# Attention on one core: a finished block's output store placed ahead of the loads of the next head's query rows in the sync engine's order

## The chip, the cores and the metric

The kernel runs on one core of a Trainium2 chip. The metric is the device time of one execution in microseconds. The engines are named as in the profile: PE (TensorE, matmuls), PEld (its weight loads), DVE (VectorE), ACT (ScalarE), POOL (GpSimd) and SP (SyncE, which issues most of the DMAs). Each engine runs its own list of instructions in order and waits on semaphores.

## The reference

A transformer layer on a 48 x 48 image of 384 channels (S = 2304 tokens): layer norm, multi-head attention with 12 heads of 32 channels and a decomposed relative position bias, a residual, a second layer norm, and a mixture of 8 experts of which each token uses two, with a residual. The change lies in the attention:

```python
attn = jnp.einsum('bqd,bkd->bqk', q * scale, k)
rel_h = jnp.einsum('bhwc,hkc->bhwk', qr, Rh)
rel_w = jnp.einsum('bhwc,wkc->bhwk', qr, Rw)
bias = (rel_h[..., :, None] + rel_w[..., None, :]).reshape(B * nh, S, S)
attn = jax.nn.softmax(attn + bias, axis=-1)
out = jnp.einsum('bqk,bkd->bqd', attn, v)
```

## The kernel before

Five phases follow each other: the projection to q, k, v; the position terms; the attention; the output projection with the gates; the experts. The change touches `phase_attention` alone.

**Units and blocks.** A head's 2304 queries are cut into 3 blocks of 768 (`QBLOCKS`, b = 0, 1, 2), its 2304 keys into 18 tiles of 128. One unit is one key tile against one block; 18 units make a block, 54 a head. For each unit PE computes the scores into PSUM (`scores`, L762 and L765, the bias folded in as extra rows of the operands), ACT takes two exponentials of them (`exps`: p_hi L849, p_f L855), DVE or POOL forms their difference p_lo (`low`, L608; POOL has every third unit), and PE multiplies both by the values (`pv`, L775) into `ps_o`. Scores run three units ahead of pv. In the same loop PE computes one more product for the row maxima of the head after (`half`, L751, operands `query_hi` and `key_hi`), 12 units behind: the first for head h+2 stands in unit k = 12 of head h+1 and waits there for `hi_in`.

**The end of a block.** After a block's last pv, ACT and DVE copy `ps_o` to `o_t` (L866, L913; two buffers). `store` on SP then waits for both copies (L660) and issues two DMAs: rows 0 to 31 to `o_d` (L661, 96 KB) and the sums (L662, 3 KB). The rows 32 to 63 of `o_t` are added to `o_d` by POOL with an accumulating DMA (`joined`, L721). `joined` waits until the store of L661 has landed (`high_out`), and stands in POOL's list between two `low`s: at unit 8 of a block in the count of POOL's own units, for the block before.

**SP's order.** `rest(h, par)` writes the order out by hand: `load_kv` (keys' lower rows and values of head h+1, 3 DMAs, 1161 KB), then for each block `load_rest` (the bias and lower query rows of head h+1, block b, into `query_rest[b]`, 4 DMAs, L642 to L645, 2160 KB, six copies of each row but the last DMA's) after a wait for the scores of block b, `store`, and for b < 2 `load_max` (the negated row maxima, by way of DRAM: L652, then L654 when that has landed). After the three blocks come `load_hi` (`key_hi` and `query_hi` of head h+2, L623 to L625, 1440 KB, for h < 10) and `load_max` of block 2. All of SP's DMAs use one queue. `rest` runs 11 times; the three stores of head 11 stand behind it.

Of the kernel before, what the change touches and what calls it, by code (L numbers as in the profile page):

```python
# [523 lines left out]
def phase_attention(nc, qk_hi_d, qk_lo_d, rel_hi_d, rel_lo_d, v_d, m_d, o_d, sums_d, key_hi0, key_rest0, room):  # L524
# [11 lines left out]
    with ExitStack() as ctx:  # L536
# [82 lines left out]
        def _(sp):  # L619
            def load_hi(h, par):  # L620
                rows = bass.ds(h * HD, HD)
                krows = bass.ds(C + h * HD, HD)
                sp.dma_start(key_hi[par][0:HD, :].bitcast(F32), qk_hi_d[krows, :]).then_inc(hi_in[par], 16)  # L623
                sp.dma_start(query_hi[par][0:HD, :].bitcast(F32), qk_hi_d[rows, :]).then_inc(hi_in[par], 16)
                sp.dma_start(query_hi[par][HD:P, :].bitcast(F32), rel_hi_d[bass.ds(h, 1), :, :].rearrange("a r n -> (a r) n")).then_inc(hi_in[par], 16)  # L625

            def load_kv(h, par):
                krows = bass.ds(C + h * HD, HD)
                sp.dma_start(key_rest[par][0:HD, :].bitcast(F32), qk_hi_d[krows, :]).then_inc(kv_in[par], 16)
                sp.dma_start(key_rest[par][HD:2 * HD, :].bitcast(F32), qk_lo_d[krows, :]).then_inc(kv_in[par], 16)  # L630
                sp.dma_start(val[par][:].bitcast(F32).rearrange("p t w -> p (t w)"), v_d[bass.ds(h, 1), :, :].rearrange("a p n -> (a p) n")).then_inc(kv_in[par], 16)

            def load_rest(h, b):

                rows = bass.ds(h * HD, HD)
                dst = query_rest[b]
                cols = slice(b * QB, (b + 1) * QB)

                def shared(src):
                    return src.rearrange("r (a n) -> r a n", a=1).broadcast_to([src.shape[0], VARIANTS, QB])  # L640
                rel = rel_lo_d[bass.ds(h, 1), :, cols].rearrange("a r n -> (a r) n")
                sp.dma_start(dst[0:HD, :, :].bitcast(F32), shared(qk_lo_d[rows, cols])).then_inc(rest_in[b], 16)  # L642
                sp.dma_start(dst[HD:2 * HD, :, :].bitcast(F32), shared(qk_hi_d[rows, cols])).then_inc(rest_in[b], 16)
                sp.dma_start(dst[2 * HD:2 * HD + SIDE, :, :].bitcast(F32), shared(rel[0:SIDE, :])).then_inc(rest_in[b], 16)
                sp.dma_start(dst[2 * HD + SIDE:TOP - 1, :, :].bitcast(F32),  # L645
                             rel[SIDE:2 * SIDE, :].rearrange("(v r) n -> r v n", r=VROWS)).then_inc(rest_in[b], 16)

            def load_max(h, b):

                row = m_d[bass.ds(h, 1), b * QB:(b + 1) * QB]  # L650
                sp.wait_ge(negt_ok, QBLOCKS * h + b + 1)
                sp.dma_start(row.rearrange("a (t p) -> (a t) p", p=P), neg_mt[b][:].bitcast(F32)).then_inc(m_out, 16)  # L652
                sp.wait_ge(m_out, 16 * (QBLOCKS * h + b + 1))
                sp.dma_start(query_rest[b][TOP - 1:TOP, :, :].bitcast(F32),  # L654
                             row.rearrange("r (a n) -> r a n", a=1).broadcast_to([1, VARIANTS, QB])).then_inc(rest_in[b], 16)

            def store(h, par, b):
                g = (QBLOCKS * par + b) % 2
                sp.wait_ge(acc_a, QBLOCKS * h + b + 2)
                sp.wait_ge(acc_d, QBLOCKS * h + b + 2)  # L660
                sp.dma_start(o_d[bass.ds(h * HD, HD), b * QB:(b + 1) * QB], o_t[g][0:HD, :, :].rearrange("r c n -> r (c n)")).then_inc(high_out[g], 16)  # L661
                sp.dma_start(sums_d[bass.ds(h, 1), b * QB:(b + 1) * QB],  # L662
                             o_t[g][VW - 1:VW, :, :].rearrange("r c n -> r (c n)")).then_inc(ot_out[g], 16)

            def rest(h, par):
                sp.wait_ge(pv_ok, UNITS * h + RING)
                load_kv(h + 1, 1 - par)
                for b in range(QBLOCKS):

                    sp.wait_ge(s_ok, UNITS * h + TILES * (b + 1))  # L670
                    load_rest(h + 1, b)
                    store(h, par, b)
                    if b < 2:
                        load_max(h + 1, b)
                if h < HEADS - 2:
                    sp.wait_ge(s_ok, UNITS * (h + 1) + LEAD)
                    load_hi(h + 2, par)
                load_max(h + 1, 2)
# [12 lines left out]
            for h in range(loop_heads):  # L691
                rest(h, h % 2)
            rest(HEADS - 2, 0)

            for g in range(2):
# [1194 lines left out]
```

## Time and profile before

| | |
|---|---|
| runs | 2271.68, 2275.77, 2276.74 us (median 2275.77) |
| profiled execution: time / span | 2276.39 / 2274.7 us |
| phases before the attention's loop (0 to 291.7 us) | PE busy 188.36 us, PEclk 0.74 |
| attention (291.7 to 1450 us) | PE busy 1141.27 of 1158.30 us, PEclk 1.00 |
| projection, gates, experts (1450 to 2274.7 us) | PE busy 726.69 of 824.70 us, PEclk 0.92 |

Busy times are those of instructions; PEclk is the granted clock of TensorE as a share of full speed. Below, the turn of a block is the start of PE's first score matmul (L762) of the loop's units 0, 18 and 36 of a head; in the trace the turns are found from the one place where two matmuls of L751 stand together just ahead of it. A block's interval runs from one turn to the next.

### The profile page before, as it was taken

The page shows a single profiled execution, that of the slowest core. Times are in us where ns is not written, and L with a number is a line of the kernel's source. Part 1 is how long each engine was busy: PE and PEld are TensorE (multiplying, and loading weights), DVE is VectorE, ACT ScalarE, POOL GpSimd, SP SyncE. Part 2 cuts the span into 40 slices and gives each one's busy share as a digit, 9 for nine tenths or more (in the row PEclk, how much of TensorE's full clock was granted, in tenths as well). Part 3 has the DMA queues.
Part 4 walks back from the last instruction along what each step waited for, and adds up shares of the span by engine and source line. Part 5 has one row for each costly group of instructions (what it writes and reads, how often), then busy time and mean ns, then how long its engine had stood idle before and what let it go on. Part 6 is the DMA issues. An engine that isn't in the chain of part 4 may idle for free. (4 is left out here: it accounts for less than half of the span.)

```text
span 2274.7 us, 34244 instructions
## 1 busy us (share of the span) xinstructions
PE 2056.3 (90%) x11132; PEld 1798.3 (79%) x11132; DVE 1435.9 (63%) x2321; ACT 1483.6 (65%) x2533; POOL 923.9 (41%) x621
## 2 busy tenths in 40 slices
PE   6955589999999999999999999674799999999998
PEld 6932278888888888888888888462688888989997
DVE  5665669999999999999999996386333443120000
ACT  3354078888888888888888889412255555555554
POOL 0061323333333333333333334380555665565553
PEclk9955789999999999999999999787699999999999
DMA  6698934565446555564565544322433443211111
GB/s 211 219 252 273 179 82 75 115 109 107 94 87 132 88 112 92 108 126 78 106 113 106 101 78 100 107 110 86 160 80 107 142 123 101 46 40 29 29 29 15
DMA packets 92823, 247.02 MB, mean 109 GB/s; under 512 B 10169, under 2 KB 44441, under 8 KB 88421
## 3 DMA queue, kind: packets, MB, share of 16 engines
q1 hardware_dynamic: 81024, 223.57, 41.2%
q0 software_dynamic: 10672, 20.46, 5.4%
q8 instruction: 101, 1.65, 0.3%
q10 hardware_dynamic: 960, 0.80, 0.1%
q14 instruction: 66, 0.53, 0.1%
HBM read 179.27 MB, written 65.52 MB: 108 GB/s over the span
## 5 line engine op out<-in xcount | busy, mean ns | idle before, releaser
L896 DVE TENSOR_REDUCE mx<-ps_m 128x1 f32<-128x384 f32 x1212 | 642.4, 553 | 100.5 <-PE ps_m L751 95.2
L608 POOL TENSOR_TENSOR p_lo<-p_f,p_hi 128x768 fp32r<-128x768 f32 x216 | 403.1, 1866 | 715.5 <-ACT p_f L855 715.5
L849 ACT ACTIVATE p_hi<-ps_s 128x768 fp32r<-128x768 f32 x648 | 529.1, 817 | 135.5 <-PE ps_s L765 132.1
L855 ACT ACTIVATE p_f<-ps_s 128x768 f32<-128x768 f32 x648 | 525.8, 811 | 13.2 <-POOL p_lo L608 13.2
L751 PE MATMUL ps_m<-key_hi,query_hi 128*128 128x384 f32 x1240 | 419.7, 345 | 43.5 <-DMA query_hi<-rel_hi_d 30.9
L608 DVE TENSOR_TENSOR p_lo<-p_f,p_hi 128x768 fp32r<-128x768 f32 x432 | 427.5, 990 | 39.5 <-ACT p_f L855 38.5
L762 PE MATMUL ps_s<-query_hi,key_hi 128*128 128x384 f32 x1296 | 338.1, 342 | 12.5 <-DMA query_rest<-m_d 10.4
L775 PE MATMUL ps_o<-p_hi,val 128*65 128x384 f32 x1296 | 331.4, 337 | 5.2 <-POOL p_lo L608 5.0
L765 PE MATMUL ps_s<-query_rest,key_rest 121*128 121x384 f32 x1296 | 331.8, 337 | 0.0
L775 PE MATMUL ps_o<-p_lo,val 128*65 128x384 f32 x1296 | 331.2, 337 | 0.0
L751 PEld LDWEIGHTS ps_m<-key_hi,query_hi 128*128 128x128 f32 x1240 | 232.2, 189 | 89.2 <-DMA query_hi<-rel_hi_d 31.2
L1670 POOL TENSOR_TENSOR h_lo<-h_f,h_hi 128x512 fp32r<-128x512 f32 x129 | 185.7, 1440 | 258.4 <-ACT h_hi L1798 256.1
L1782 ACT COPY z_sb<-ps_z 128x512 f32<-128x512 f32 x129 | 75.8, 588 | 265.4 <-PE ps_z L1724 265.4
L762 PEld LDWEIGHTS ps_s<-query_hi,key_hi 128*128 128x128 f32 x1296 | 231.4, 189 | 21.9 <-issue 11.4
L765 PEld LDWEIGHTS ps_s<-query_rest,key_rest 121*128 121x128 f32 x1296 | 238.0, 189 | 0.0
L1724 PE MATMUL ps_z<-w_ring,xg_hi 128*128 x774 | 223.8, 397 | 4.8 <-POOL xg_lo L1666 4.8
L1745 PE MATMUL ps_o<-w_ring,h_hi 128*128 x1032 | 214.7, 350 | 11.6 <-POOL h_lo L1670 11.6
L775 PEld LDWEIGHTS ps_o<-p_lo,val 128*65 128x65 f32 x1296 | 175.2, 135 | 50.6
L775 PEld LDWEIGHTS ps_o<-p_hi,val 128*65 128x65 f32 x1296 | 175.9, 136 | 33.4 <-POOL p_lo L608 8.5
L1745 PEld LDWEIGHTS ps_o<-w_ring,h_hi 128*128 128x128 f32 x1032 | 175.4, 188 | 15.4 <-issue 15.2
L1724 PEld LDWEIGHTS ps_z<-w_ring,xg_hi 128*128 128x128 f32 x774 | 144.6, 189 | 29.0 <-issue 5.2
L1792 ACT ACTIVATE h_f<-ps_h,b_sb 128x128 f32<-128x128 f32 x516 | 147.8, 370 | 6.7 <-issue 1.2
(247 smaller groups left out, 2242.7 us busy)
## 6 DMA issues: line engine op xcount, KB each, us to landing
query_rest<-rel_lo_d SPq DMA_DIRECT2D x36, 864.0 KB
query_rest<-qk_lo_d SPq DMA_DIRECT2D x36, 576.0 KB
query_rest<-qk_hi_d SPq DMA_DIRECT2D x36, 576.0 KB
query_hi<-rel_hi_d SPq DMA_DIRECT2D x12, 864.0 KB, 17.0
w_raw__19867<-w_u SPq DMA_DIRECT2D x12, 768.0 KB, 5.3
w_raw__19868<-w_u SPq DMA_DIRECT2D x12, 768.0 KB, 4.6
w_raw__19869<-w_u SPq DMA_DIRECT2D x12, 768.0 KB, 4.4
w_raw__19870<-w_u SPq DMA_DIRECT2D x12, 768.0 KB, 4.4
```

The costliest lines, as they stand in the source:

```text
L608: engine.tensor_tensor(p_lo[r][:], p_f[idx % 2], p_hi[r][:].bitcast(F32), ALU.subtract).then_inc(lo_done(0, idx)[0], 1)
L751: pe.matmul(ps[:, c, 0:TB], query_hi[tp][:, tile], key_hi[tp][:, keys], start=True, stop=True).then_inc(mm_ok, 1)
L762: pe.matmul(ps_s[:, bank + c, 0:TB], key_hi[par][:, j * P:(j + 1) * P], query_hi[par][:, b * QB + c * TB:b * QB + (c + 1) * TB], start=Tru ...
L765: last = pe.matmul(ps_s[:, bank + c, 0:TB], key_rest[par][:, j * P:(j + 1) * P], query_rest[b][:, j // 3, c * TB:(c + 1) * TB], start=Fals ...
L775: last = pe.matmul(ps_o[0:VW, c, 0:TB], val[par][:, j, :], part[r][:, c, :], start=(j == 0 and part is p_hi), stop=(j == TILES - 1 and par ...
L849: act.activation(p_hi[r][:], ps_s[:, bank:bank + 2, 0:TB], ACT.Exp).then_inc(hi_ok, 1)
L855: act.activation(p_f[idx % 2], ps_s[:, bank:bank + 2, 0:TB], ACT.Exp).then_inc(f_ok, 1)
L896: dve.tensor_reduce(mx[s // TILES][:, s // 3 % 6, col:col + 1], ps_m[:, c, 0:TB], AX.X, ALU.max).then_inc(mx_ok, 1)
L1670: pool.tensor_tensor(h_lo[u % H_RING][:], h_f[u % 2][:], h_hi[u % H_RING][:].bitcast(F32), ALU.subtract).then_inc(hlo_ok, 1)
L1724: last = pe.matmul(ps_z[:, u % 2, :], v[s % 2][:, k, :], moe.ring[:, cols], start=(n == 0), stop=(n == 8))
L1745: last = pe.matmul(ps_o[:, s % 2, 0:C], v[u % H_RING][:, b, :], moe.ring[:, cols], start=(c == 0 and n == 0), stop=(c == CHUNKS - 1 and n ...
L1792: last = act.activation(h_f[u % 2][:, b, :], ps_h[:, u % 2, b, :], ACT.Gelu, bias=bias)
```

## The change

`store` moves up in the loop over the blocks, from behind `load_rest` to ahead of it and of the wait that `load_rest` has:

```diff
                 load_kv(h + 1, 1 - par)
                 for b in range(QBLOCKS):
 
+                    store(h, par, b)
                     sp.wait_ge(s_ok, UNITS * h + TILES * (b + 1))
                     load_rest(h + 1, b)
-                    store(h, par, b)
                     if b < 2:
                         load_max(h + 1, b)
```

No other engine's list changes. On SP, at a head's block 0, the list before ran from `load_kv` (L629 to L631) through `load_rest` to the store:

```order
L629 DMA key_rest<-qk_hi_d 32x2304 [waits pv_ok]
L630 DMA key_rest<-qk_lo_d 32x2304
L631 DMA val<-v_d 128x1170
L642 DMA query_rest<-qk_lo_d 32x6x768 [waits s_ok]
L643 DMA query_rest<-qk_hi_d 32x6x768
L644 DMA query_rest<-rel_lo_d 48x6x768
L645 DMA query_rest<-rel_lo_d 8x6x768
L661 DMA o_d<-o_t 32x768 [waits acc_d,acc_a]
L662 DMA sums_d<-o_t 1x768
```

The same place with the change:

```order
L629 DMA key_rest<-qk_hi_d 32x2304 [waits pv_ok]
L630 DMA key_rest<-qk_lo_d 32x2304
L631 DMA val<-v_d 128x1170
L661 DMA o_d<-o_t 32x768 [waits acc_d,acc_a]
L662 DMA sums_d<-o_t 1x768
L642 DMA query_rest<-qk_lo_d 32x6x768 [waits s_ok]
L643 DMA query_rest<-qk_hi_d 32x6x768
L644 DMA query_rest<-rel_lo_d 48x6x768
L645 DMA query_rest<-rel_lo_d 8x6x768
```

The store with its wait for the two copies now has only `load_kv` between itself and the `load_max` before; the four loads stand behind that wait.

At a head's block 2, SP before ran from the four loads through the store to `load_hi` (L623 to L625):

```order
L642 DMA query_rest<-qk_lo_d 32x6x768 [waits s_ok]
L643 DMA query_rest<-qk_hi_d 32x6x768
L644 DMA query_rest<-rel_lo_d 48x6x768
L645 DMA query_rest<-rel_lo_d 8x6x768
L661 DMA o_d<-o_t 32x768 [waits acc_d,acc_a]
L662 DMA sums_d<-o_t 1x768
L623 DMA key_hi<-qk_hi_d 32x2304 [waits s_ok]
L624 DMA query_hi<-qk_hi_d 32x2304
L625 DMA query_hi<-rel_hi_d 96x2304
```

With the change it is:

```order
L661 DMA o_d<-o_t 32x768 [waits acc_d,acc_a]
L662 DMA sums_d<-o_t 1x768
L642 DMA query_rest<-qk_lo_d 32x6x768 [waits s_ok]
L643 DMA query_rest<-qk_hi_d 32x6x768
L644 DMA query_rest<-rel_lo_d 48x6x768
L645 DMA query_rest<-rel_lo_d 8x6x768
L623 DMA key_hi<-qk_hi_d 32x2304 [waits s_ok]
L624 DMA query_hi<-qk_hi_d 32x2304
L625 DMA query_hi<-rel_hi_d 96x2304
```

The four loads now stand directly ahead of `load_hi`, behind the store's wait. Block 1 has the same exchange, with a `load_max` behind it.

## Rows read from the trace of the kernel before

**Rows 1.** Page, part 1: busy time, share of the span, instructions.

```profile
PE 2056.3 (90%) x11132; PEld 1798.3 (79%) x11132; DVE 1435.9 (63%) x2321; ACT 1483.6 (65%) x2533; POOL 923.9 (41%) x621
```

**Rows 2.** Windows, the 11 intervals after a block 0: length, busy (count), clock, DMA.

```profile
...
623.08:656.94 33.86, 32.41 (x183) 28.40 (x182) 30.94 (x50) 27.81 (x39) 12.02 (x7) 1.00 0.56 106
721.07:753.30 32.23, 32.04 (x182) 28.44 (x182) 29.26 (x50) 27.79 (x39) 12.07 (x7) 1.00 0.55 112
...
sum 364.53, PE 355.54 PEld 312.46 DVE 332.14 ACT 305.84 POOL 132.74; mean PE 32.32 PEld 28.41 DVE 30.19 ACT 27.80 POOL 12.07
```

**Rows 3.** Windows, the 21 other intervals between turns, 363.64 to 1368.07 us.

```profile
...
461.09:493.10 32.01, 31.82 (x183) 28.55 (x182) 29.07 (x50) 27.81 (x39) 11.83 (x7) 1.00 0.40 65
...
688.97:721.07 32.10, 31.91 (x182) 28.58 (x182) 29.06 (x50) 27.80 (x39) 11.80 (x7) 1.00 0.64 125
...
sum 673.39, PE 669.37 PEld 599.94 DVE 610.39 ACT 583.85 POOL 248.11; mean PE 31.87 PEld 28.57 DVE 29.07 ACT 27.80 POOL 11.81
```

**Rows 4.** Waits of POOL, 330 to 1380 us: total, times, longest.

```profile
POOL o_d L721 <- DMA o_d<-o_t: 52.6, 13, 5.4
```

**Rows 5.** Timeline of POOL, 630 to 650 us: start, duration, instruction, [idle before <- releaser].

```profile
634.83 1.84 POOL L608 TENSOR_TENSOR p_lo<-p_f,p_hi 128x768 fp32r<-128x768 f32 x1 [3.39 <-ACT p_f L855]
642.03 0.78 POOL L721 DMA_DIRECT2D o_d<-o_t  x1 [5.36 <-DMA o_d<-o_t]
```

**Rows 6.** Timeline of POOL, 730 to 740 us.

```profile
...
738.35 0.78 POOL L721 DMA_DIRECT2D o_d<-o_t  x1 [3.67 <-DMA o_d<-o_t]
...
```

**Rows 7.** Timeline of PE, 641 to 647 us.

```profile
...
644.73 0.57 PE L775 MATMUL ps_o<-p_hi,val 128*65 128x384 f32 x2 [0.89 <-POOL p_lo L608]
...
```

**Rows 8.** Timeline of SP at a block 0, 617 to 625 us.

```profile
...
621.28 0.43 SPq L642 DMA_DIRECT2D query_rest<-qk_lo_d  x1
...
623.80 0.68 SPq L661 DMA_DIRECT2D o_d<-o_t  x1
...
```

**Rows 9.** Source view of L661, 330 to 1380 us: time to landing.

```profile
DMA to landing us min/median/max: 12.8/13.3/18.5
```

**Rows 10.** Source view of L631 (`val`), 330 to 1380 us: time to landing.

```profile
DMA to landing us min/median/max: 7.3/8.0/9.1
```

**Rows 11.** Timeline of SP at a block 2, 683 to 692 us.

```profile
...
685.75 0.43 SPq L642 DMA_DIRECT2D query_rest<-qk_lo_d  x1
...
688.99 0.32 SPq L661 DMA_DIRECT2D o_d<-o_t  x1
...
689.67 0.30 SPq L623 DMA_DIRECT2D key_hi<-qk_hi_d  x1
...
690.48 0.42 SPq L625 DMA_DIRECT2D query_hi<-rel_hi_d  x1
```

**Rows 12.** Source view of L625, all ten of `rest`: time to landing.

```profile
DMA to landing us min/median/max: 16.4/17.1/18.7
```

**Rows 13.** Timeline of PE, 710.9 to 711.3 us.

```profile
...
711.14 0.34 PE L751 MATMUL ps_m<-key_hi,query_hi 128*128 128x384 f32 x1
```

**Rows 14.** DMA view, issues of 588 to 594 us: KB, us to landing.

```profile
query_hi<-rel_hi_d SPq DMA_DIRECT2D x1, 864.0 KB, 17.9
```

**Rows 15.** DMA view, issues of 1268 to 1274 us.

```profile
query_hi<-rel_hi_d SPq DMA_DIRECT2D x1, 864.0 KB, 18.1
```

**Rows 16.** Timeline of SP, 488 to 496 us.

```profile
...
491.54 0.44 SPq L642 DMA_DIRECT2D query_rest<-qk_lo_d  x1
...
495.04 0.42 SPq L625 DMA_DIRECT2D query_hi<-rel_hi_d  x1
```

**Rows 17.** Windows behind a block 2: columns as in the first windows above.

```profile
695.00:698.00 3.00, 3.00 (x19) 2.69 (x18) 2.46 (x5) 2.52 (x4) 1.86 (x1) 1.00 1.05 145
...
707.50:711.00 3.50, 3.50 (x22) 3.19 (x22) 3.18 (x6) 3.04 (x5) 0.30 (x1) 1.00 0.00 0
```

**Rows 18.** Waits of SP, 330 to 1380 us.

```profile
SPq L652 <- ACT neg_mt L851: 830.2, 32, 27.9
...
SPq L660 <- DVE o_t L913: 27.6, 21, 1.4
```

## The prediction

> **What bounds the kernel now.** I read the page first: PE is busy for 90% of the span, more than any other engine [rows 1]. The change lies in the attention, so I cut that stage into its blocks and asked which ones are longer than the others. The reader is to see two kinds. The 21 intervals that follow a block 1 or 2 take 673.39 us together, 32.07 each, with PE busy for 31.87 [rows 3]: PE is the bound there, at granted clock 1.00, which is 2.4 GHz. The 11 intervals that follow a block 0 take 364.53 us, 33.14 each, and they differ among themselves, from 32.23 to 33.86 [rows 2]. Something other than PE ends last in them, by 364.53 - 11 x 32.07 = 11.8 us in all.
>
> POOL's waits name it: `joined` (L721) waits for the store's DMA, 52.6 us in 13 waits [rows 4]. Two of the 13, together 2.2 us, stand in other intervals and lengthen nothing; the other 11 hold 50.4 us. One of them, step by step: POOL ends a p_lo at 636.67, stands at the join until 642.03 (5.36 us) and only then goes on to its next p_lo [rows 5]; PE, which needs that p_lo, stands for 0.89 us at 644.73 [rows 7], and once more, shorter, behind DVE. POOL has idle time of its own, 3.39 us ahead of a p_lo [rows 5], so a short wait is hidden: the smallest of the 11, 3.67 us [rows 6], stands in the interval of 32.23. With 3.5 us hidden in each, 50.4 - 11 x 3.5 = 11.9, the same amount by another way.
>
> The store is late because of what is ahead of it in the queue. Behind `load_kv`, SP issues `load_rest` from 621.28 and the store at 623.80 [rows 8]; it lands 18 us later, just ahead of the join's 642.03 [rows 5], near the longest of all stores, 18.5 us [rows 9]. After a block 1 or 2 the store also stands behind `load_rest`, but not behind `load_kv`, and lands in about 13 us, the median [rows 9], in time for the join.
>
> **The change part by part.**
>
> *Instructions.* None is added or removed; the same DMAs are issued in another order.
>
> *The store at block 0 (11 times).* At block 2 SP stands at the store until the copies are done, and issues it 0.02 us after the turn at 688.97 [rows 3, 11]. At block 0 the turn is at 623.08 [rows 2]. So SP gets to it at about 623.1 instead of 623.80. Ahead of it in the queue is `load_kv` alone. Its last part lands after 7.3 to 9.1 us [rows 10], here, issued half a microsecond ahead of `load_rest`, by 629.9 at the latest; I put the store's landing at 629 to 630. POOL asks for it at 636.67 [rows 5]. All 11 waits fall away with 6 us in hand. **Gain 11.8 us**; at least 364.53 - 11 x 32.23 = 10.0 if the interval of the shortest wait is the true floor, at most 364.53 - 11 x 32.01 = 12.4 with the shortest interval of all [rows 2, 3].
>
> *The loads behind the store's wait.* At block 0 `load_rest` moves from 621.28 to about 623.8, at blocks 1 and 2 from 685.75 to where `load_hi` stood, 689.67, so 3.92 us later [rows 11]. What is queued behind it on SP is `load_max` after blocks 0 and 1. It waits 830.2 us in 32 times for ACT anyway, 26 us on average [rows 18], which covers the delay; PE reads `query_rest` later still, since it waits for that same `load_max`. Cost nothing; without this cover it would be 2.5 to 3.9 us a block. The wait at L660 itself is 27.6 us in 21 waits of at most 1.4 [rows 18] and does not grow, since the copies come when they came.
>
> *`load_hi` after block 2 (10 times).* Here the cover is thin. The last of its DMAs is issued 4.73 us after the first `load_rest` and lands 17.0 us later [rows 11, 12], 21.7 us after that first load. The DMA engines have no pause in this: share 1.05 in the middle, zero after 707.5 [rows 17]. The seven loads are one backlog, so moving its start by 3.92 moves its end nearly as much. The store's 99 KB of 3699 KB no longer lie in it: 99/3699 x 21.7 = 0.6, I take 0.5. New landing: 689.67 + 21.7 - 0.5 = 710.9. PE needs it at 711.14, for the first L751 of the head after [rows 13], that is 21.5 us after the new first load. So the typical head escapes by 0.2 us, and a head whose loads took over 22.0 us before (21.5 + 0.5) would stall. Over the ten the time from first load to last landing ran from 21.2 to 22.8. Three are above 22.0: 4.73 + 17.9 = 22.6 [rows 14], 4.73 + 18.1 = 22.8 [rows 15], and 3.50 + 18.7 = 22.2, where SP was late [rows 12, 16]. Their stalls are 0.7 + 0.8 + 0.2 = 1.7, and PE's restart costs some 0.2 each: in the interval of 33.86, with its two stops, PE's busy time is 32.41 against 31.87 [rows 2, 3], 0.27 a stop. **Loss 2.3 us.** From below it is 0 (the backlog may shrink by more than the store); from above, with no credit for the store, eight of the ten land late, 4.7 + 8 x 0.2 = 6.3, and if every head were like the slowest, 10 x (0.8 + 0.2) = 10.
>
> The Trainium skill (DMA: Bandwidth & Descriptors, Anatomy of one DMA) fits a DMA as about 2.0 us plus bytes over 436 GB/s, measured for DMAs issued by GpSimd. By that, as an estimate, the 3.69 MB of the seven loads would be in after 10.5 us, the loss would be nothing and the time 2264.0, inside the own range of the forecast below. The rows show 21.7 us and 145 GB/s in the middle of it, so I go by the rows.
>
> *Sum.* -11.8 + 2.3 = -9.5 us. The profiled execution took 2276.39 us, 0.6 above the median of the runs, 2275.77. Against its own time that gives 2266.9, against the median **2266.3 us**, 0.42% less. About 0.2% (4.5 us) is what a measurement of this kernel can tell from no change.
>
> **The rivals.**
>
> *`load_hi` becomes the bound (slower).* The first L751 of each head waits for `query_hi`, and PE, the bound, stands there ten times. Against it: only three of ten heads are over the edge, by under 1 us. For it: the edge is 0.2 us from the typical head, and the backlog holds a stretch with DMA share above 1 at only 145 GB/s [rows 17]. If the seven loads, now issued without a pause, all ran at that rate, 3.69 MB would take 25.4 us: 3.9 late, 39 us over ten heads, and 2276 - 11.8 + 39 = 2303. It outweighs the gain when the landing is on average 1.2 us beyond the need, and passes +0.2% at 1.6, where the slowest of the ten stands 0.8 beyond. The Trainium skill (DMA: Bandwidth & Descriptors, Rules for kernel authors) advises to issue a DMA early and wait for it late; this change issues 3600 KB later for the sake of 99, and by that rule it would lose. The rows grant that it loses, but only what is beyond the slack. Chance 6%.
>
> *The two cancel (no change).* Landings 0.5 to 1.2 us beyond the need on all ten heads cost 7 to 14 us with the restart: 2271 to 2278. Chance 11%.
>
> *The store stays late (the change does not do what it says).* The queue ahead still holds `load_kv`, and if the store landed over 14 us after its issue, POOL would wait on. Then nothing is gained and the loss stays: 2278. Against it: `val`, directly ahead of it, lands in 9.1 us at most [rows 10]. Chance 3%.
>
> **How the numbers follow.** The forecast has the remaining 80%. Its own range: gain 12.4 with loss 0, to gain 10.0 with loss 6.3, so 2263.4 to 2272.1. The runs before spread from 4.1 below their median to 1.0 above, and the second rival starts at 2271; the range is 2262 to 2274. Faster by over 0.2% (below 2271.2) is the forecast and a little less: 0.80. Within 0.2% takes the second and third rivals: 0.14. Slower: 0.06.
>
> **What would show it.** The 11 intervals after a block 0 at 32.0 to 32.2 us, and no wait of L721 for `o_d` in them; the store at block 0 landing in 5 to 8 us; the first L642 at block 2 issued 0.7 us after the turn; `query_hi` landing 21 to 22.3 us after it; PE waits for `query_hi` in about three heads, under 1 us each. It would be wrong if such waits stood in all ten heads, above 1 us; if PE waited for `query_rest`; or if POOL's waits had gone and the intervals stayed long.

## Result

The changed kernel takes 2271.93 us (median of 22 runs, 2267.60 to 2275.46), the kernel before 2275.81 (22 runs): ratio 0.9982, 95% interval 0.9976 to 0.9989, so 2.5 to 5.5 us less where 9.5 were forecast. Its profiled execution took 2271.55 us, with a span of 2269.8. The time lies in the stated range of 2262 to 2274, at 5.6 us above the forecast of 2266.3; the gain is well short of the one that was forecast.

The half of the gain at block 0 came out whole. Windows of the changed kernel, the intervals that follow a block 0 (columns as in [rows 2]):

```profile
...
618.68:650.69 32.01, 31.82 (x182) 28.56 (x182) 29.07 (x50) 27.79 (x39) 11.77 (x7) 1.00 0.48 97
716.00:748.10 32.10, 31.91 (x183) 28.57 (x182) 29.06 (x50) 27.77 (x39) 11.79 (x7) 1.00 0.47 95
...
sum 352.72, PE 350.60 PEld 314.25 DVE 319.69 ACT 305.55 POOL 129.78; mean PE 31.87 PEld 28.57 DVE 29.06 ACT 27.78 POOL 11.80
```

The 11 intervals now sum to 352.72 us instead of 364.53 [rows 2], 32.07 each, exactly the floor of [rows 3]: 11.8 us gained. POOL's waits from 330 to 1380 us are down to one row, and no wait for `o_d` is among them, where [rows 4] had 52.6 us:

```profile
POOL p_lo L608 <- ACT p_f L855: 670.9, 196, 5.4
```

The same windows after a block 2, ten of them, tell where it went:

```profile
...
488.23:522.00 33.77, 32.18 (x183) 28.52 (x182) 29.17 (x50) 27.77 (x39) 11.74 (x7) 1.00 0.68 133
...
682.73:716.00 33.27, 32.14 (x183) 28.49 (x182) 29.16 (x50) 27.77 (x39) 11.76 (x7) 1.00 0.68 136
...
sum 329.04, PE 321.19 PEld 285.07 DVE 291.69 ACT 277.73 POOL 117.56; mean PE 32.12 PEld 28.51 DVE 29.17 ACT 27.77 POOL 11.76
```

Before, these ten summed to 320.66 us; now they are 8.4 us longer. PE's waits over the same time name the reason, a wait that the kernel before did not have there:

```profile
PE ps_m L751 <- DVE mx L896: 6.2, 32, 0.2
PE ps_m L751 <- DMA query_hi<-rel_hi_d: 5.8, 9, 1.4
```

One of the nine, on PE's timeline, at the place of [rows 13]:

```profile
...
705.99 0.44 PE L751 MATMUL ps_m<-key_hi,query_hi 128*128 128x384 f32 x1 [0.93 <-DMA query_hi<-rel_hi_d]
...
```

SP's timeline at that block 2, as in [rows 11], shows the store first, the four loads from 683.44 and `load_hi` behind them:

```profile
682.75 0.33 SPq L661 DMA_DIRECT2D o_d<-o_t  x1
...
683.44 0.32 SPq L642 DMA_DIRECT2D query_rest<-qk_lo_d  x1
...
685.70 0.57 SPq L623 DMA_DIRECT2D key_hi<-qk_hi_d  x1
...
686.77 0.55 SPq L625 DMA_DIRECT2D query_hi<-rel_hi_d  x1
```

The ten landings of L625, after their issue, against [rows 12]:

```profile
DMA to landing us min/median/max: 17.3/19.4/20.2
```

And those of the stores, against [rows 9], without the first one, which took 5.3 us. At block 0 they now land 3.4 to 5.3 us after their issue, otherwise mostly in under 2:

```profile
DMA to landing us min/median/max: 1.7/1.8/4.5
```

From the first turn to the last the loop took 1037.92 us before and 1034.55 after: -11.8 + 8.4 = -3.4. The 8.4 is what one profile shows; a second profile of the same kernel, in the next section, has 11.3.

### The profile page after: what moved, and what is told of

It is laid out like the page before. It is cut to its first block and busy times, and to the rows that moved or that the text cites. A ratio compares the mean times of both kernels' runs of the same rounds, so it can differ in the third digit from the quotient of the medians.

```text
span 2269.8 us, 34244 instructions
## 1 busy us (share of the span) xinstructions
PE 2056.3 (91%) x11132; PEld 1801.0 (79%) x11132; DVE 1423.4 (63%) x2321; ACT 1481.7 (65%) x2533; POOL 919.2 (40%) x621
## 5 line engine op out<-in xcount | busy, mean ns | idle before, releaser
L608 POOL TENSOR_TENSOR p_lo<-p_f,p_hi 128x768 fp32r<-128x768 f32 x216 | 398.1, 1843 | 767.8 <-ACT p_f L855 767.8
L751 PE MATMUL ps_m<-key_hi,query_hi 128*128 128x384 f32 x1240 | 419.4, 345 | 44.5 <-DMA query_hi<-rel_hi_d 35.7
L608 DVE TENSOR_TENSOR p_lo<-p_f,p_hi 128x768 fp32r<-128x768 f32 x432 | 414.2, 959 | 37.5 <-ACT p_f L855 36.4
L751 PEld LDWEIGHTS ps_m<-key_hi,query_hi 128*128 128x128 f32 x1240 | 232.5, 189 | 89.0 <-DMA query_hi<-rel_hi_d 39.3
```

The lines of the kernel that those rows point to most:

```text
L608: engine.tensor_tensor(p_lo[r][:], p_f[idx % 2], p_hi[r][:].bitcast(F32), ALU.subtract).then_inc(lo_done(0, idx)[0], 1)
L751: pe.matmul(ps[:, c, 0:TB], query_hi[tp][:, tile], key_hi[tp][:, keys], start=True, stop=True).then_inc(mm_ok, 1)
```

## Experiments

Theory A: the gain at block 0 is whole, and the late `load_hi` takes most of it back. Rivals B and C: the gain is smaller outside the profile, or the late `load_rest` itself costs. Two further theories are on why `load_hi` was later than forecast: D, that POOL's join, which now meets the loads sooner, holds them up; E, that the store never took time of the loads, so that moving it out saved none. A stand, below, is a time in which PE has to wait.

**Block 0 alone.**

```diff
-                    store(h, par, b)
+                    if b == 0:
+                        store(h, par, b)
                     sp.wait_ge(s_ok, UNITS * h + TILES * (b + 1))
                     load_rest(h + 1, b)
+                    if b > 0:
+                        store(h, par, b)
```

> The store goes ahead of the loads at block 0 alone; blocks 1 and 2 keep the old order. Theory A (the gain at block 0 is whole, and the late load_hi after block 2 took most of it back): the 11 intervals after a block 0 at 32.1 us, no PE wait for query_hi, the loop 11 to 12 us shorter than before, ratio to before about 0.995. Theory B (the gain of the missing POOL waits is itself smaller without the profiler, and load_hi explains little): ratio stays near that of the whole change, 0.998.

2261.80 us, ratio 0.9939 (0.9924 to 0.9953). The loop is 11.8 us shorter than before. Windows after a block 0 and after a block 2, their sums:

```profile
sum 352.71, PE 350.58 PEld 314.25 DVE 319.57 ACT 305.53 POOL 129.84; mean PE 31.87 PEld 28.57 DVE 29.05 ACT 27.78 POOL 11.80
```

```profile
sum 320.69, PE 318.77 PEld 285.75 DVE 290.51 ACT 277.79 POOL 118.30; mean PE 31.88 PEld 28.58 DVE 29.05 ACT 27.78 POOL 11.83
```

The first has the gain, the second no loss. A holds and B falls; if anything the timed gain (10.7 to 17.3 us) is above that of the profile.

**`load_hi` ahead of `load_rest` after block 2**, the store first at all blocks:

```diff
                     store(h, par, b)
+                    if b == 2 and h < HEADS - 2:
+                        sp.wait_ge(s_ok, UNITS * (h + 1) + LEAD)
+                        load_hi(h + 2, par)
                     sp.wait_ge(s_ok, UNITS * h + TILES * (b + 1))
                     load_rest(h + 1, b)
...
-                if h < HEADS - 2:
-                    sp.wait_ge(s_ok, UNITS * (h + 1) + LEAD)
-                    load_hi(h + 2, par)
```

> The store goes ahead of the loads at all three blocks, but after block 2 load_hi goes ahead of load_rest. Theory A: load_hi lands some 10 us after its issue, PE never waits for query_hi, ratio about 0.995 as with block 0 alone. Rival C (what costs is load_rest coming 4 us later, at all blocks, or the store's new place itself): ratio stays near 0.998, with PE waiting for something else than query_hi.

2262.48 us, ratio 0.9937 (0.9923 to 0.9952). The landings of L625:

```profile
DMA to landing us min/median/max: 7.6/8.6/9.3
```

No wait for `query_hi` is left, while `load_rest` is later still at block 2. C falls: the late `load_rest` costs nothing, as the prediction said.

**Blocks 1 and 2 alone**, the mirror of the first (`if b > 0` and `if b == 0` exchanged).

> The store goes ahead of the loads at blocks 1 and 2 alone; block 0 keeps the old order. If the change is the plain sum of its two halves: the intervals after block 0 long again by 10 to 13 us in all (POOL waits for the store), PE's stands for query_hi as in the whole change, so the intervals after block 2 long by 8 us; 8 us slower than before, ratio 1.003 to 1.004. If the halves are linked (the late load_hi arises only because block 0 runs ahead): no PE wait for query_hi, ratio 1.000.

2286.51 us, ratio 1.0050 (1.0031 to 1.0070). Sums of the windows after a block 0 and after a block 2:

```profile
sum 367.51, PE 357.11 PEld 313.63 DVE 331.18 ACT 305.68 POOL 132.46; mean PE 32.46 PEld 28.51 DVE 30.11 ACT 27.79 POOL 12.04
```

```profile
sum 332.64, PE 322.87 PEld 286.51 DVE 291.52 ACT 277.91 POOL 117.56; mean PE 32.29 PEld 28.65 DVE 29.15 ACT 27.79 POOL 11.76
```

Both halves are there by themselves: 14.8 us above the floor after block 0, as before or more, and 12.0 after block 2. The late `load_hi` does not need block 0 to run ahead. The loss is 12.0 against 8.4 in the first profile of the whole change, but the second profile of it, below, has 11.3, so that nothing can be read from the difference; the section on the hardware names a part of it.

**The join at unit 14**, with the change and without it (`JOIN = 8` becomes `JOIN = 14` in either kernel).

> The whole change, with POOL's joined at unit 14 of a block instead of 8, so that its accumulating DMA falls behind the seven loads instead of among them. Theory D (that DMA, which now meets the loads earlier, lengthens them): the time from the first load to the last landing falls from 22.2 us on average to 21.7 or less, PE's waits for query_hi fall by 3 us or more in all. Theory E (the loads take as long without the store as with it; the credit of 0.5 us was never there): it stays at 22.0 to 22.2 and the time at 0.998.

> The order of before, with POOL's joined at unit 14 instead of 8. Theory A: the store that lands 18 us after its issue is no longer waited for, the 11 intervals fall to 32.1 us, load_hi stays where it was: ratio about 0.995 without any reordering on SP. For the loads: by theory D the first load to last landing falls below 22.0 on average, by theory E it equals that of the whole change with the join at unit 14. If POOL's waits were not what lengthened the intervals: ratio 1.000.

With the change: 2266.06 us, ratio 0.9961 (0.9949 to 0.9973). Without: 2260.60, ratio 0.9934 (0.9920 to 0.9949), on a par with the first two. A store that lands up to 19.4 us after its issue, as in this run, does no harm if nobody asks for it before; nothing on SP has to move. The profile of the former contradicted its own timing: its loop, 1034.46 us, was as long as that of the whole change, with one stand of PE doubled in cost (see the last section), while its timed runs, taken against the kernel before, gained some 5 us more than those of the whole change. So it was run again, beside the whole change and a join at unit 11.

> The whole change once more, beside the same kernel with the join at units 11 and 14, on one chip: its ten stands of PE for query_hi between 4 and 8 us in all, first load to last landing 22.1 to 22.4 us, ratio 0.998.

> The whole change with the join at unit 14, again: in its profile the loop was as long as that of the whole change, yet its timed runs were 5 us shorter. If the join among the loads costs (theory D): the loads are 0.2 to 0.5 us shorter than in the whole change beside it, and the time 3 to 6 us shorter, ratio 0.996. If the first timing was chance: ratio 0.998.

> The whole change with the join at unit 11, some 18.7 us after the turn, so among the last loads (load_hi) instead of 13.5 us after it, among load_rest. Theory D with the place of no account: as the whole change, 0.998. If the accumulating DMA delays only what it meets: loads as long or longer than in the whole change, since it meets load_hi itself. If theory E holds alone, all three kernels of this set agree.

The whole change: 2270.59 us, ratio 0.9983 (0.9973 to 0.9993). Join at 14: 2265.89, ratio 0.9967 (0.9954 to 0.9980). Join at 11: 2266.28, ratio 0.9974 (0.9963 to 0.9986). PE's waits for `query_hi` in the three profiles, in that order:

```profile
PE ps_m L751 <- DMA query_hi<-rel_hi_d: 7.5, 8, 1.9
```

```profile
PE ps_m L751 <- DMA query_hi<-rel_hi_d: 1.8, 5, 0.4
```

```profile
PE ps_m L751 <- DMA query_hi<-rel_hi_d: 1.6, 4, 0.6
```

The ten windows after a block 2 in this second profile of the whole change:

```profile
sum 331.94, PE 322.46 PEld 286.49 DVE 291.65 ACT 277.89 POOL 117.59; mean PE 32.25 PEld 28.65 DVE 29.17 ACT 27.79 POOL 11.76
```

That is 11.3 us above the kernel before, where the first profile had 8.4. One head makes most of the difference: its stand was 1.91 us and its interval 35.83, against 1.40 and 33.77. A loss of 8 us is thus no fixed quantity; it depends on how far single landings reach beyond the need.

D holds in part, and the place is of account: moving the join alone takes 4 to 5 us off the time of the whole change. It harms where the change has put it, and not among the last loads. The expectation that a join among the loads of `load_hi` would be as bad was wrong.

**The wait moved, the store not**: after block 2 the wait for the two copies stands ahead of the loads, the store behind them.

```diff
-                    store(h, par, b)
+                    if b < 2:
+                        store(h, par, b)
+                    else:
+                        sp.wait_ge(acc_a, QBLOCKS * h + b + 2)
+                        sp.wait_ge(acc_d, QBLOCKS * h + b + 2)
                     sp.wait_ge(s_ok, UNITS * h + TILES * (b + 1))
                     load_rest(h + 1, b)
+                    if b == 2:
+                        store(h, par, b)
```

> The whole change, but after block 2 only the wait for the two copies goes ahead of the loads; the store itself stays behind them, so its 99 KB lie among the seven loads again, and the seven loads start where the change put them. By the prediction's step (the store takes its share of the backlog, 0.5 us): landing 0.5 us later than in the whole change, 22.7 us after the first load on average, PE stands 5 us more over the ten heads, ratio about 1.000. By theory E (the store rides free): 22.0 to 22.3 us, time as the whole change, 0.998.

2264.85 us, ratio 0.9952 (0.9938 to 0.9967), faster than both hypotheses said. The expectation had the loads start where the change put them; in fact they start 0.7 us sooner, at the turn, since the two store DMAs no longer take SP's time ahead of them. PE has one wait for `query_hi`, of 0.3 us. The loads did not get longer by having the store among them again (21.89 in the table below). The run does not separate this from the join, though: POOL, which asks 13.5 us after the turn, now stood there for the store, 2.8 to 3.5 us at each head, so the join fell later too, 16.4 to 17.0 us after the first load.

**Four more stores**, once among the loads (order of before, join at 14) and once ahead of them (the change, join at 14). The four move rows of `key_hi` to a part of DRAM that is written anew later. Left out here are a semaphore of their own and the waits for it:

```diff
                     store(h, par, b)
+                    if b == 2 and h < HEADS - 2:
+                        for n in range(4):
+                            sp.dma_start(xn_d[n * 64:(n + 1) * 64, :].rearrange("(p a) c -> p (a c)", a=2),
+                                         key_hi[1 - par][HD * n:HD * (n + 1), 0:QB].bitcast(F32)).then_inc(extra, 16)
```

> The order of before with the join at unit 14, and behind the store of block 2 four more stores of 96 KB each (rows of key_hi to a part of DRAM that is written anew later; extra traffic that the result doesn't need), ahead of load_hi. If a store takes its share of the backlog: last landing 4 x 0.55 = 2.2 us later than with the join at unit 14 alone, 23.9 us after the first load. If stores ride free: under 22.3. In between: the free room is used up after so many.

> The whole change with the join at unit 14, and four more stores of 96 KB each directly ahead of load_rest after block 2 (extra traffic that the result doesn't need). If stores issued just ahead lengthen the loads behind them: first load to last landing above the 22.0 us of the same kernel without them, by up to 4 x 0.3 = 1.2 us. If what is ahead doesn't matter: 22.0. In both cases the loads start 1.9 us later by SP's four issues, so PE stands about 2 us more at each of the ten heads, ratio near 1.005.

Among the loads: 2264.08 us, ratio 0.9946 (0.9929 to 0.9963), no wait for `query_hi`, and a landing between the two expectations (22.65 us, in the table below). Ahead of them: the loads keep their length (21.97), but the time, 2297.19 us, ratio 1.0087 (1.0063 to 1.0110), is well above the 1.005 expected: ten waits for `query_hi`, 24.9 us together, and more behind them, as the last section shows. The join at unit 14 comes 19.5 to 21.5 us after the first load here, ahead of the last landing, since the loads start late.

**The store behind all loads** (order of before, join at 14, the store after block 2 behind `load_hi`).

> The order of before with the join at unit 14, but the store after block 2 behind load_hi, so that the seven loads are issued without a store among them or ahead of them, from the old place. If a store among the loads takes time of theirs: first load to last landing below the 21.7 us that it had with the store among them. If it rides free: 21.6 to 21.8. If the loads are longer whenever no store lies among them: 22.0, as in the whole change with the join at unit 14. No PE wait in any case.

2260.79 us (two runs), ratio 0.9924 (0.9895 to 0.9953), no wait for `query_hi`. The loads took 21.90 us, between the expectations of 21.8 and 22.0, which it doesn't tell apart; that they get shorter without a store among them is out.

The table sets the profiles side by side by the disputed time, from the issue of the first `load_rest` to the last landing, averaged over the ten heads (issue of L625 less that of L642, plus L625's time to landing). Single heads differ by about 0.5 us, and two profiles of one kernel by 0.13 and 0.26 in the mean, so a mean is good to some 0.2.

| kernel | the store after block 2 | join, us after the first load | first load to last landing, us |
|---|---|---|---|
| before | among the loads | 16.5 to 17.1 | 21.90 |
| block 0 alone | among | as before | 21.82 |
| wait moved, store not | among | 16.4 to 17.0 | 21.89 |
| the change; again | ahead | 12.8 | 22.16; 22.29 |
| blocks 1 and 2 alone | ahead | 12.8 | 22.36 |
| the change, join at 11 | ahead | 18.1 | 21.60 |
| the change, join at 14; again | ahead | 23.2 to 23.3 | 21.99; 21.73 |
| before, join at 14 | among | 25.3 to 27.3 | 21.68 |
| store behind all, join at 14 | behind | 25.4 to 27.3 | 21.90 |
| four more ahead, join at 14 | ahead | 19.5 to 21.5 | 21.97 |
| four more among, join at 14 | among | 26.1 to 27.3 | 22.65 |

Two things stand out. With the join out of the way, one store among the loads (21.68) costs nothing that can be told from the scatter against none (21.73 to 21.99); four more cost 0.97, 0.24 each, where each one's share of the bytes would be 0.55. And the three profiles with the join at 12.8 us are the longest but for the four extra stores: 22.27 on average, against 21.60 to 21.90 with it at 16.4 to 18.1. The difference, some 0.4, is only twice what a mean is good to, but the timed runs, which are 4 to 5 us shorter with the join moved, say the same.

## Why the prediction was wrong

- **What bounds the blocks, and why:** right. The 11.8 us after block 0 were POOL's waits for the store, they went when the store landed early, and by the amount forecast.
- **The store at block 0:** right in its effect, too cautious in size. It was put to land at 629 to 630, 6 to 7 us after its issue; it lands in 3.4 to 5.3.
- **`load_rest` later at no cost:** right, and shown by the run with `load_hi` ahead of it.
- **`load_hi` after block 2:** the step that failed. Place and mechanism were named, and the slack of 21.5 us was exact: where PE need not wait, its first L751 starts 22.1 to 22.2 us after the turn, and the loads start 0.7 after it. The size was wrong, 8.4 us (11.3 in the second profile) instead of 2.3. The term that was mis-sized is the landing, "689.67 + 21.7 - 0.5 = 710.9". The 0.5 for the store's share of the bytes was not there to be had: the loads take as long without the store. Nor did the loads keep their length. Starting them 3.9 us later put the join 12.8 us after their start instead of 16.8, where it costs them some 0.4. On average the loads landed 22.2 us after the first one's issue, 0.7 beyond the slack, instead of 21.4 and just inside it. So the landings lie 6.6 us beyond the slack in sum over ten heads (22.16 less 21.5, ten times), not 1.7 over three; what is left of the 8.4, 1.8, can be put down to PE's restart, near the 0.2 a stand that was forecast. Nor did single heads keep their lengths, as the forecast of three late ones took for granted: the third and tenth, 22.6 and 22.8 before, came at 21.75 and 22.10, and the second, 22.2 before, at 22.99.
- **The bounds:** "with no credit for the store" gave 6.3, 2 us short of what came, since the join's effect on the loads was not thought of. The rival that the two cancel, put at 11%, described landings 0.5 to 1.2 us beyond the need on all ten heads. That is near what happened: the landings lay 0.2 to 1.5 us beyond it, 0.7 on average, PE stood in nine of ten, and 2271.93 lies in the 2271 to 2278 of that rival, near its lower end. The two do not cancel quite, as the interval of the ratio excludes 1. That the time lies in the stated range is no merit of the sum: the range was drawn so wide that it reached 3 us into this rival's.
- **The Trainium skill:** its rule to issue a DMA early and wait for it late (DMA: Bandwidth & Descriptors, Rules for kernel authors), by which the change would lose, was given too little weight: the change did not lose, but the deferral cost 8.4 of the 11.8 us. By its fit for the time of a DMA issued by GpSimd (same page, Anatomy of one DMA) there would have been no loss; the traces disagree, with 21.6 to 22.4 us for loads that an estimate by the fit puts at 10.5.

Why one store adds nothing to the loads is not settled. The Trainium skill says (DMA: Bandwidth & Descriptors, Two DMAs through the same engine are not ordered) that a DMA engine's descriptors are pipelined and that its read and write sides are separate queues; a store reads SBUF and writes DRAM, the loads do the reverse, which would fit. No run here shows it. Nor is it shown what the join meets at 12.8 us that it does not meet at 16.8.

## What to carry to other kernels

When a small store is pulled ahead of large loads, the whole backlog behind it moves by the wait and the issue time of the store, here 3.2 and 0.7 us. Price that by the slack of its last member, in every head, and do not count on the moved bytes to shorten the backlog: here they gave nothing back. A term that sits 0.2 us from an edge and counts ten times should be priced on both sides of the edge, not at its middle. Ask first whether the late transfer has to be early at all: having POOL ask 10.5 us later gave 0.9934 without touching the order of the loads.

## What the hardware showed that was not expected

A stand of PE costs more than its length when the granted clock falls with it. In the first run of the change with the join at unit 14, PE stood 1.86 us for `query_hi`, and its matmuls then took longer:

```profile
510.17 0.44 PE L751 MATMUL ps_m<-key_hi,query_hi 128*128 128x384 f32 x1 [1.86 <-DMA query_hi<-rel_hi_d]
...
511.04 0.84 PE L775 MATMUL ps_o<-p_lo,val 128*65 128x384 f32 x2
...
512.00 0.84 PE L762 MATMUL ps_s<-query_hi,key_hi 128*128 128x384 f32 x2
```

Windows of that stretch (PEclk is the third number from the end):

```profile
508.30:510.17 1.87, 0.01 (x2) 0.01 (x1) 0.61 (x2) 1.51 (x2) 1.87 (x2) 1.00 0.00 0
510.17:513.60 3.43, 3.43 (x11) 3.03 (x12) 1.12 (x2) 0.08 (x1) 0.55 (x1) 0.55 0.22 29
513.60:517.00 3.40, 3.40 (x21) 3.00 (x20) 3.10 (x5) 2.82 (x5) 0.00 (x0) 0.96 0.00 0
```

The clock was 0.55 of full speed for 3.4 us, near the lower of its two levels (1.2 and 2.4 GHz), and the interval grew to 35.75 us, 3.7 above the floor for a stand of 1.86. In the first profile of the whole change the longest stand was 1.40 us and the clock stayed up:

```profile
511.96 0.44 PE L751 MATMUL ps_m<-key_hi,query_hi 128*128 128x384 f32 x1 [1.40 <-DMA query_hi<-rel_hi_d]
512.25 0.51 PE L775 MATMUL ps_o<-p_hi,val 128*65 128x384 f32 x2
```

The length of a stand alone does not decide it. In the run with four stores ahead the clock fell behind six of the ten stands, the shortest of them 1.78 us, and stayed at 1.00 behind the four others, the longest of them 2.27. Two heads of that run had stands of equal length (L759 is the L751 of the other kernels):

```profile
1118.93 0.60 PE L759 MATMUL ps_m<-key_hi,query_hi 128*128 128x384 f32 x1 [1.89 <-DMA query_hi<-rel_hi_d]
...
1218.95 0.44 PE L759 MATMUL ps_m<-key_hi,query_hi 128*128 128x384 f32 x1 [1.89 <-DMA query_hi<-rel_hi_d]
```

Their intervals differ by 1.6 us, and so does the clock in them:

```profile
1094.70:1130.52 35.82, 33.74 (x183) 29.83 (x183) 29.18 (x50) 27.78 (x39) 11.74 (x7) 0.95 0.71 137
1194.73:1228.93 34.20, 32.12 (x183) 28.55 (x182) 29.16 (x50) 27.78 (x39) 11.73 (x7) 1.00 0.74 143
```

What else decides it is open; no run here varies it. The ten stands of that run, 24.9 us in all, lengthened the intervals by 38.6.

The loads of the second head took 23.0 us or more in five of the seven profiles that have the store ahead of them after block 2 and `load_hi` behind. In the run of blocks 1 and 2 alone PE stood 1.86 us there, the clock fell, and the interval took 35.75; in the second profile of the whole change it stood 1.91, with the same end.
